# Retention layer of a six-sublayer decoder on one core: head selection accumulated onto the cross product in two alternating banks, the norm in two fused steps, small copies on ScalarE

## The chip, the core and the metric

The kernel runs on one core of one Trainium2 chip. A core has TensorE (PE, matrix products into the eight banks of PSUM), VectorE (DVE), ScalarE (ACT), GpSimd (POOL) and the queue engine SyncE (SP). Every engine runs its own list of instructions in order, and they wait for each other by semaphores that the program counts by hand. The metric is the device time of one execution in microseconds (us), as the median of several runs.

## The reference

The program is a decoder of two blocks with three sublayers each; after each sublayer x = layernorm(x + sublayer(x)). x is 16 tiles (the batch) of 128 positions by 128 channels, all in fp32. The changed sublayer is the fourth, a retention layer with 16 heads of 8 channels:

```python
qkv = x @ W_qkv
q, k, v = split_heads(...)                                  # (b, 16, 128, 8)
ret = jnp.einsum('bhtd,bhsd->bhts', q, k) * decay           # decay: causal gamma**(t-s), per head
inner = jnp.einsum('bhts,bhsd->bhtd', ret, v)
cross = jnp.einsum('bhtd,hde->bhte', q, past_kv) * inner_decay
r = inner + cross
mu, var = mean and variance of r over heads, positions and channels of one batch entry
yn = (r - mu) * jax.lax.rsqrt(var + EPS)
out = yn * gn_weight (per head) + gn_bias (per head)
x = _layernorm(x + out)
```

Before it stands a soft mixture of experts, whose last stage is called combine in the kernel; after it a cross attention (xa1) and a feed-forward layer with weights rounded to 8 bits.

## The kernel before, in words

One tile is one batch entry: 128 partitions by 128 columns. Each engine has a function `retention(j, par)` that issues its part of one iteration t = 2j + par. The iterations are software-pipelined by hand: iteration t takes steps of tile t+2 (load, transpose, projections), t+1 (scores), t (values), t-1 (group norm) and t-2 (layer norm). The order inside `retention` is the order in which the engine works; nothing reorders it. Iterations -2 to 1 and 12 to 17 are written out, and 2 to 11 are a loop of two iterations per turn.

The steps of one tile on TensorE are, by their lines: transpose of x (L1671, into bank 1), projections of q, k and v (L1689 to L1691, bank 0), cross product of q with the block-diagonal past_kv (L1683, bank 0), scores of the sixteen heads (L1661, eight matmul instructions into banks 2 to 5), products of the decayed scores with v (L1703, bank 6: four heads lie one above the other, padded to 32 rows), and the head selection (L1677): with the matrix `sel8` it gathers the heads' 8 rows from the copied bank 6 and turns them back to positions by channels, into bank 7. Two matmuls with a constant 1/128 (L1694, L1708) sum a per-partition mean, and later a per-partition second moment, over the partitions.

VectorE multiplies the scores by the decay in two halves (L1212), copies v into its padded form `vpad` (L1254), adds head selection and cross product into `gr` (L1222), takes its statistics (L1224, L1227), forms the second moment around the common mean (L1243, L1245, L1247), adds epsilon (L1257), and, an iteration later, normalises (L1231), multiplies by the group weight (L1233), adds the residual `xr` (L916) and does the layer norm (L919, L924, L931). ScalarE copies out of PSUM: x transposed (L844), the cross product (L849), q and k (L856), the value products (L861). GpSimd copies x in (L531), raises to the power -0.5 (L400 and L554), adds the group bias to x (L544) and expands q with the head mask into the score operand `qexp` (L550). Between its iterations 1 and 2 GpSimd does one all-reduce (L566) for the weights of the last layer.

The head selection of tile t-1 waits for the copied value products and for `r_ve` of tile t-2, that is until VectorE has read the last value of the old tile from bank 7, which has one buffer:

```python
pe.wait_ge(r_po, t)
if not (num(t) and t < 2):
    pe.wait_ge(r_ve, t - 1)
for r in range(4):
    ins = MM(bank[:, 7, 32 * r:32 * r + 32], rpo[:, 1 - par, r, :], sel8[:, :], start=True, stop=True)
ins.then_inc(r_sel, 1)
```

At the stage's end the iterations 15 to 17 are interleaved with the first steps of xa1 and with the rounding of the last layer's weights on VectorE (`fake_quant`).

## Time and profile before

| | |
|---|---|
| median of 3 runs | 1098.24 us (1097.62 to 1107.17) |
| the profiled execution's own time | 1098.36 us |
| span of its trace | 1096.6 us |
| TensorE matmuls busy | 859.3 us (78%) |
| TensorE weight loads busy | 529.0 us (48%) |
| VectorE busy | 787.7 us (72%) |
| ScalarE busy | 502.2 us (46%) |
| GpSimd busy | 549.7 us (50%) |
| mean granted TensorE clock | 0.894 of full speed |

The span runs from the first to the last recorded instruction, and 1.8 us of the execution lie around it. Busy shares are averages over stages of different kind; the retention layer is the stretch from about 772 to 917 us, and only its own rows tell what limits it. The granted clock has two levels, full speed (2.4 GHz) and half of it; a mean between them says how the time was shared.

### The profile page before, as it was taken

What the parts mean: (1) busy time and instruction counts of PE and PEld (TensorE: products, weight loads), DVE (VectorE), ACT (ScalarE), POOL (GpSimd) and SP (SyncE); (2) the same over time, 40 slices, a digit from 0 to 9 for tenths busy, and PEclk for the clock granted to TensorE, in tenths of its full rate; (3) what the DMA queues carried; (4) which work ended last, traced back from release to release, by engine and by line L of the source; (5) the groups of instructions that cost most, each with busy time, mean ns of one, the idle gap of its engine ahead of it and who ended that gap; (6) DMA issues with size and microseconds to landing.
All of it is one profiled execution on the core that took longest, in us unless ns stands there. A gap on an engine that the chain in (4) does not pass through costs nothing.

```text
span 1096.6 us, 16166 instructions
## 1 busy us (share of the span) xinstructions
PE 859.3 (78%) x5467; PEld 529.0 (48%) x5482; DVE 787.7 (72%) x1249; ACT 502.2 (46%) x854; POOL 549.7 (50%) x448
## 2 busy tenths in 40 slices
PE   6957898885799995677776677998767866999876
PEld 2312343332566663233232226998545644777554
DVE  1456988997689993888888843987657767488723
ACT  2656675751467672544544422111212214477731
POOL 0009988980123322698989873775234422133322
PEclk9977999998699997889889867999979867799998
DMA  5000000001100000000000032011000000000001
GB/s 129 13 1 0 1 0 1 0 1 39 24 17 13 17 4 1 0 0 1 1 0 1 1 83 71 1 46 30 2 1 0 1 5 5 5 9 9 2 1 39
DMA packets 22883, 15.76 MB, mean 14 GB/s; under 512 B 8763, under 2 KB 19231, under 8 KB 22703
## 3 DMA queue, kind: packets, MB, share of 16 engines
q1 hardware_dynamic: 21436, 13.02, 4.4%
q10 hardware_dynamic: 1398, 2.12, 0.7%
q8 instruction: 27, 0.44, 0.2%
q14 instruction: 22, 0.18, 0.1%
HBM read 14.08 MB, written 1.05 MB: 14 GB/s over the span
## 4 chain that ended last, share of the span: by engine, by line
PE 36%; DVE 30%; issue 15%; POOL 11%; ACT 5%; DMA 1%; DVEq 1%; ACTq 1%; POOLq 0%; another core or an unknown queue 0%; SPq 0%
PE bank L1567 6%; POOL slots L468 4%; DVE arena L986 4%; DVE arena L1045 3%; PE bank L1338 3%; PE bank L1646 3%; DVE slotsT L986 2%; DVE mxn L1132 2%; PE bank L1431 2%; PE bank L1384 2%; DVE spare L986 2%; PE bank L1498 2%; DVE arena L1047 2%; PE bank L1638 2%; POOL slots L520 2%
## 5 line engine op out<-in xcount | busy, mean ns | idle before, releaser
L1567 PE MATMUL bank<-slots,X 128*128 128x512 f32 x128 | 83.3, 811 | 58.5 <-POOL slots L468 58.5
L398 POOL TENSOR_SCALAR lnve<-lnmv 128x1 f32<-128x1 f32 (+1 forms) x72 | 21.4, 297 | 205.3 <-DVE lnmv L924 198.6
L413 POOL TENSOR_TENSOR arena<-slots,arena 128x2048 f32<-128x2048 f32 x16 | 72.0, 4525 | 94.7 <-ACT slots L664 94.7
L451 POOL TENSOR_TENSOR arena<-arena,hm 128x480 f32<-128x480 f32 x32 | 31.6, 988 | 145.7 <-ACT arena L735 145.7
L1045 DVE TENSOR_REDUCE arena<-bank 128x8 f32<-128x960 f32 x64 | 73.8, 1153 | 28.7 <-PE bank L1431 20.3
L986 DVE TENSOR_TENSOR_SCAN arena<-bank,arena 128x1024 f32<-128x1024 f32 x32 | 71.3, 2271 | 25.1 <-ACT bank L677 15.1
L677 ACT ACTIVATE bank<-arena 128x508 f32<-128x508 f32 (+1 forms) x128 | 83.0, 685 | 8.7 <-DVE arena L986 3.5
L714 ACT COPY arena<-bank 120x512 f32<-120x512 f32 x128 | 69.9, 606 | 31.8 <-PE bank L1450 31.4
L1567 PEld LDWEIGHTS bank<-slots,X 128*128 128x128 f32 x128 | 31.6, 258 | 107.5 <-POOL slots L468 69.5
L473 POOL TENSOR_TENSOR arena<-slotsT,mxp 128x2048 f32<-128x2048 f32 x16 | 72.3, 4519 | 7.6 <-DVE mxp L1122 7.6
L1047 DVE TENSOR_TENSOR arena<-bank,arena 128x960 f32<-128x960 f32 x64 | 74.1, 1158 | 2.2
L468 POOL TENSOR_TENSOR slots<-slots,rD 128x2048 f32<-128x2048 f32 x16 | 58.2, 3639 | 29.1 <-DVE rD L1134 29.1
L1450 PE MATMUL bank<-ident,arena 128*120 128x128 f32 x512 | 71.0, 284 | 0.4 <-ACT arena L714 0.4
L931 DVE TENSOR_SCALAR X<-lny,lnmv,lnrs 128x128 f32<-128x128 f32 (+1 forms) x80 | 54.3, 691 | 21.6 <-POOL lnrs L400 21.4
L1542 PE MATMUL bank<-phiT,xT 128*128 128x512 f32 x128 | 67.6, 610 | 1.9 <-ACT xT L778 1.6
L1384 PE MATMUL bank<-arena,ident 128*128 128x512 f32 x128 | 65.5, 637 | 1.4 <-DVE arena L986 1.4
L664 ACT COPY slots<-bank 128x512 f32<-128x512 f32 x64 | 37.5, 586 | 55.4 <-PE bank L1374 43.4
L1450 PEld LDWEIGHTS bank<-ident,arena 128*120 128x120 f32 x512 | 60.3, 147 | 1.6 <-issue 0.8
L1126 DVE TENSOR_TENSOR slots<-bank,mxn 128x1024 f32<-128x1024 f32 x32 | 39.0, 1220 | 29.0 <-PE bank L1567 28.9
L1646 PE MATMUL bank<-phiT,slotsT 128*128 128x128 f32 x512 | 59.8, 275 | 0.0
L1646 PEld LDWEIGHTS bank<-phiT,slotsT 128*128 128x128 f32 x512 | 58.4, 192 | 0.0
L834 ACT COPY slotsT<-bank 128x512 f32<-128x512 f32 x32 | 17.4, 589 | 76.6 <-PE bank L1638 76.6
(254 smaller groups left out, 2158.5 us busy)
## 6 DMA issues: line engine op xcount, KB each, us to landing
rC<-in_ctx SPq DMA_DIRECT2D x32, 60.0 KB, 1.8
arena<-in_x SPq DMA_DIRECT2D x4, 256.0 KB, 3.7
arena<-in_c_decay SPq DMA_DIRECT2D x1, 1024.0 KB, 4.8
out<-X SPq DMA_DIRECT2D x4, 256.0 KB, 2.3
rC<-in_mask_Bx1xSxS_ik SPq DMA_DIRECT2D x16, 60.0 KB, 1.9
arena<-in_L_attn_conv_w ACTq DMA_DIRECT2D x1, 512.0 KB, 5.3
arena<-in_L_attn_W_in ACTq DMA_DIRECT2D x1, 256.0 KB, 3.7
arena<-in_L_ffn_W_fc SPq DMA_DIRECT2D x1, 256.0 KB, 2.9
```

The source lines that it names most:

```text
L413: pool.tensor_tensor(hb[(2 * q + c) % 4].rearrange("p (s n) -> p s n", s=4), Bb[:, q % 2, :].rearrange("p (s n) -> p s n", s=4), mid(dtx_a ...
L468: pool.tensor_tensor(v, v, bc(rD[:, t % 2, :].unsqueeze(2), PS), ALU.mult).then_inc(e_Dn, 1)
L473: pool.tensor_tensor(EC[:, t, :].rearrange("p (n s) -> p n s", s=PS), lgc[:, t % 2, :].rearrange("p (n s) -> p n s", s=PS), mid(mxp[:, t % ...
L677: ins = A(bank[:, 2 * hf + i, :].rearrange("p (j n) -> p j n", j=GT)[:, :, 1:P], dt_all[:, c, ds(GW * g, GW)].rearrange("p (j n) -> p j n" ...
L714: act.copy(pT[0:SK, par, 4 * r:4 * r + 4, :], bank[0:SK, 6 + r % 2, :].rearrange("p (h n) -> p h n", h=4)).then_inc(a_ptc, 1)
L986: dve.tensor_tensor_scan(h, bank[:, 2 * hf:2 * hf + 2, :].rearrange("p b n -> p (b n)"), h, 0.0, ALU.mult, ALU.add).then_inc(m_h, 1)
L1045: RED(m.rearrange("p b h n -> p b (h n)"), s, AX.X, ALU.max).then_inc(a_max, 1)
L1047: TT(sc[:, par, 8 * hf:8 * hf + 8, :].rearrange("p (b h) n -> p b h n", b=2), s, m.to_broadcast([P, 2, 4, SK]), ALU.subtract).then_inc(a_s ...
L1384: ins = MM(bank[:, 4 + c, :], I, hb[(2 * q + c) % 4][:, GW * n:GW * n + GW], start=False, stop=(q == 3 and n == 3))
L1450: ins = pe.transpose(bank[0:SK, 6 + r % 2, P * i:P * i + P], sc[:, par, 4 * r + i, :], I)
L1567: ins = MM(bank[:, ACC[b], :], X[:, t, :], slots[:, t % 2, 512 * b:512 * b + 512], start=(t == 0), stop=(t == NT - 1), skip_group_check=True)
L1646: ins = MM(bank[:, 4 + par, 0:D], slotsT[:, par, c, :], Yt[:, c, :], start=(c == 0), stop=(c == EC_N - 1))
```

## The change

Head selection and cross product now end in one bank. The cross product of tile t is written to bank 7 or 1, alternately (`RB`), and starts the accumulation; the four selection matmuls add onto it. The sum `gr`, the copied cross product `crs` and their two instructions go. The transpose of x moves from bank 1 to the free columns of bank 0. The statistics are taken from the bank. The norm is done in two fused steps: (r - mu) * weight as soon as the mean is there, into `gt1`, and, an iteration later, `gt1` * rstd + `xr`, straight into the layer norm's input. The copies of v and of the mean, and the add of epsilon, move from VectorE to ScalarE. The order of the steps changes on TensorE and VectorE.

```diff
+        epsc = sm[:, 96:97]
+        RB = (7, 1)
...
# ScalarE
                 if ok(t + 2):
                     act.wait_ge(r_tr, t + 3)
...
-                    act.copy(xT[:, par, 0:P], bank[:, 1, 0:P]).then_inc(r_xT, 1)
-                if ok(t + 1):
-                    act.wait_ge(r_cr, t + 2)
...
-                    act.copy(crs[:, 1 - par, :], bank[:, 0, 3 * P:4 * P]).then_inc(r_crc, 1)
...
+                    act.copy(xT[:, par, 0:P], bank[:, 0, 3 * P:4 * P]).then_inc(r_xT, 1)
...
+                if ok(t - 1):
+                    act.wait_ge(r_m1, t)
+                    act.copy(gsc[:, 1 - par, 0:1], bank[:, RB[1 - par], P:P + 1]).then_inc(r_mu, 1)
+                if ok(t + 2):
+                    if not (num(t) and t < 0):
+                        act.wait_ge(r_pv, t + 1)
+                    act.copy(vpad[:, par, :, 0:HD], bank[:, 0, 2 * P:3 * P].rearrange("p (h n) -> p h n", h=NH)).then_inc(r_v, 1)
...
+                if ok(t - 1):
+                    act.wait_ge(r_m2, t)
+                    A(gsc[:, 1 - par, 2:3], bank[:, RB[1 - par], P + 1:P + 2], ACT.Identity, bias=epsc).then_inc(r_ve, 1)
...
# VectorE
+                if ok(t + 1):
+                    decayed(t + 1, q, 0)
+                if ok(t - 2):
+                    dve.wait_ge(r_rs, t - 1)
+                    dve.wait_ge(r_xr, t - 1)
+                    dve.wait_ge(r_a, t - 1)
+                    STT(lny[:, par, 0, :], gt1[:, par, :], gsc[:, par, 3:4], xr[:, par, :], ALU.mult, ALU.add).then_inc(lny_s, 1)
+                    ln_moments(LN_RET + t - 2, par, lny[:, par, 0, :], 1)
                 if ok(t - 1):
-
                     dve.wait_ge(r_sel, t)
-                    dve.wait_ge(r_crc, t)
-                    TT(gr[:, q, :], bank[:, 7, 0:D], crs[:, q, :], ALU.add).then_inc(r_r, 1)
...
+                    dve.bn_stats(gst[:, q, :], bank[:, RB[1 - par], 0:D]).then_inc(r_d, 1)
...
                 if ok(t + 1):
                     decayed(t + 1, q, 1)
...
-                    dve.tensor_copy(vpad[:, par, :, 0:HD], bank[:, 0, 2 * P:3 * P].rearrange("p (h n) -> p h n", h=NH)).then_inc(r_v, 1)
                 if ok(t - 1):
-                    dve.wait_ge(r_m2, t)
-                    TS(gsc[:, q, 2:3], bank[:, 7, P + 1:P + 2], LN_EPS, None, ALU.add).then_inc(r_ve, 1)
+                    dve.wait_ge(r_mu, t)
+                    STT(gt1[:, q, :].rearrange("p (h e) -> p h e", e=HD), bank[:, RB[1 - par], 0:D].rearrange("p (h e) -> p h e", e=HD),
+                        gsc[:, q, 0:1], bc(gnw.unsqueeze(2), HD), ALU.subtract, ALU.mult).then_inc(r_a, 1)
...
# TensorE
+                if ok(t + 1):
+                    pe.wait_ge(r_qk, t + 2)
+                    scores(t + 1, 1 - par)
                 if ok(t + 2):
                     pe.wait_ge(r_xs, t + 3)
                     if not (num(t) and t < -1):
-                        pe.wait_ge(r_xT, t + 2)
-                    pe.transpose(bank[:, 1, 0:P], xs[:, par, :], I).then_inc(r_tr, 1)
+                        pe.wait_ge(r_qk, t + 2)
+                        pe.wait_ge(r_v, t + 2)
+                    pe.transpose(bank[:, 0, 3 * P:4 * P], xs[:, par, :], I).then_inc(r_tr, 1)
                 if ok(t - 1):
                     pe.wait_ge(r_po, t)
+                    for r in range(4):
+                        ins = MM(bank[:, RB[1 - par], 32 * r:32 * r + 32], rpo[:, 1 - par, r, :], sel8[:, :], start=False, stop=True, skip_group_check=True)
+                    ins.then_inc(r_sel, 1)
+                if ok(t):
                     if not (num(t) and t < 2):
                         pe.wait_ge(r_ve, t - 1)
...
+                    MM(bank[:, RB[par], 0:D], qkT[:, par, 0:P], kvbd, start=True, stop=False, skip_group_check=True).then_inc(r_cr, 1)
...
                 if ok(t - 1):
                     pe.wait_ge(r_v2, t)
+                    pe.wait_ge(r_a, t)
```

The last lines but one are the order of TensorE's work. One iteration of it (13, written out behind the loop) stands here, before: transpose, selection, cross product, scores, three projections, first mean, values, second mean.

```order
L1671 MATMUL bank<-ident,xs 128x128
L1677 MATMUL bank<-sel,arena 128x32 x4
L1683 MATMUL bank<-arena 128x128
L1661 MATMUL bank<-arena 128x512 x4
L1689 MATMUL bank<-xT,arena 128x128
L1690 MATMUL bank<-xT,arena 128x128
L1691 MATMUL bank<-arena,xT 128x128
L1694 MATMUL bank<-arena,mean_w 128x1
L1703 MATMUL bank<-arena 32x128 x16
L1708 MATMUL bank<-arena,mean_w 128x1
```

The same iteration of TensorE after; lines of the changed kernel are numbered up to ten lower.

```order
L1653 MATMUL bank<-arena 128x512 x4
L1667 MATMUL bank<-ident,xs 128x128
L1671 MATMUL bank<-sel,arena 128x32 x4
L1676 MATMUL bank<-arena 128x128
L1679 MATMUL bank<-xT,arena 128x128
L1680 MATMUL bank<-xT,arena 128x128
L1681 MATMUL bank<-arena,xT 128x128
L1684 MATMUL bank<-arena,mean_w 128x1
L1692 MATMUL bank<-arena 32x128 x16
L1698 MATMUL bank<-arena,mean_w 128x1
```

The scores have gone from the fourth place to the first, ahead of transpose and selection, and the cross product is that of an older tile.

On VectorE the same iteration reads before, from the layer norm's bn_aggr to the next tile's sum:

```order
L924 BN_AGGR lnmv<-lnst 128x2
L1212 TENSOR_TENSOR arena<-bank,arena 128x1024
L1243 COPY arena<-bank 128x1
L1245 TENSOR_TENSOR arena<-arena 128x1
L1247 TENSOR_SCALAR arena<-arena 128x1
L1212 TENSOR_TENSOR arena<-bank,arena 128x1024
L1254 COPY arena<-bank 128x16x8
L1257 TENSOR_SCALAR arena<-bank 128x1
L931 TENSOR_SCALAR X<-lny,lnmv,lnrs 128x128
L1222 TENSOR_TENSOR arena<-bank,arena 128x128
```

And VectorE's whole iteration after:

```order
L1221 TENSOR_TENSOR arena<-bank,arena 128x1024
L1233 SCALAR_TENSOR_TENSOR lny<-arena,xr 128x128
L928 BN_STATS lnst<-lny 128x6
L933 BN_AGGR lnmv<-lnst 128x2
L1237 BN_STATS arena<-bank 128x6
L1240 BN_AGGR arena<-arena 128x2
L1221 TENSOR_TENSOR arena<-bank,arena 128x1024
L1245 SCALAR_TENSOR_TENSOR arena<-bank,arena 128x128
L1247 TENSOR_TENSOR arena<-arena 128x1
L1249 TENSOR_SCALAR arena<-arena 128x1
L940 TENSOR_SCALAR X<-lny,lnmv,lnrs 128x128
```

The first decay multiply now stands ahead of the norms, the layer norm's input ahead of the statistics of the younger tile, and the value that the second mean needs comes after the second multiply instead of before it.

## Rows read from the trace of the kernel before

**Rows 1.** Timeline, TensorE's score blocks of tiles 5 and 15: start us, us, engine, line, operation.

```profile
810.35 1.14 PE L1661 MATMUL bank<-arena 32*128 32x512 f32 x8
...
881.23 1.74 PE L1661 MATMUL bank<-arena 32*128 32x512 f32 x8
```

**Rows 2.** Timeline of a beat; brackets: idle before it, and what ended that.

```profile
843.80 0.38 PE L1708 MATMUL bank<-arena,mean_w 128*128 128x1 f32 x2 [1.12 <-DVE arena L1247]
...
844.04 0.31 PE L1671 MATMUL bank<-ident,xs 128*128 128x128 f32 x1
...
845.28 1.05 PE L1677 MATMUL bank<-sel,arena 128*128 128x32 f32 x8 [0.93 <-DVE arena L1257]
...
846.37 0.29 DVE L1222 TENSOR_TENSOR arena<-bank,arena 128x128 f32<-128x128 f32 x1 [0.98 <-PE bank L1677]
...
846.70 0.29 DVE L1224 BATCH_NORM_STATS2 arena<-arena 128x6 f32<-128x128 f32 x1
...
847.15 0.18 DVE L1227 BATCH_NORM_AGGREGATE arena<-arena 128x2 f32<-128x6 f32 x1 [0.16 <-DVE arena L1224]
847.25 0.32 DVE L1231 TENSOR_SCALAR arena<-arena 128x128 f32<-128x128 f32 x1
...
850.22 0.16 DVE L1245 TENSOR_TENSOR arena<-arena 128x1 f32<-128x1 f32 x1
...
850.42 0.27 DVE L1247 TENSOR_SCALAR arena<-arena 128x1 f32<-128x1 f32 x1
850.61 1.21 DVE L1212 TENSOR_TENSOR arena<-bank,arena 128x1024 f32<-128x1024 f32 x1
...
850.75 0.38 PE L1708 MATMUL bank<-arena,mean_w 128*128 128x1 f32 x2 [1.04 <-DVE arena L1247]
...
851.36 0.33 PE L1671 MATMUL bank<-ident,xs 128*128 128x128 f32 x1 [0.24 <-issue]
851.74 0.28 DVE L1254 COPY arena<-bank 128x128 f32<-128x128 f32 x1
...
852.14 1.08 PE L1677 MATMUL bank<-sel,arena 128*128 128x32 f32 x8 [0.45 <-DVE arena L1257]
```

**Rows 3.** Busy time by stretch: PE, PEld, DVE, ACT, POOL, then clock, DMA share, GB/s.

```profile
810.35:881.23 70.88, 56.02 (x611) 40.99 (x610) 54.84 (x161) 14.45 (x39) 29.53 (x58) 0.90 0.00 0
```

**Rows 4.** Timeline, a score block and the decay multiply behind it.

```profile
781.79 1.14 PE L1661 MATMUL bank<-arena 32*128 32x512 f32 x8
...
782.97 1.23 DVE L1212 TENSOR_TENSOR arena<-bank,arena 128x1024 f32<-128x1024 f32 x1 [0.42 <-PE bank L1661]
```

**Rows 5.** Groups of ScalarE by line: busy us, mean ns, idle before.

```profile
L734 ACT ACTIVATE arena<-bank,ab 128x128 f32<-128x128 f32 x32 | 11.7, 367 | 3.4 <-PE bank L1481 3.4
```

**Rows 6.** Timeline, the cross product of tile 1, at the stage's start.

```profile
776.37 0.46 PE L1683 MATMUL bank<-arena 128*128 128x128 f32 x2 [1.76 <-DVE arena L1254]
```

**Rows 7.** Timeline behind GpSimd's all-reduce.

```profile
800.72 0.25 POOL L398 TENSOR_SCALAR lnve<-lnmv 128x1 f32<-128x1 f32 x1 [6.74 <-issue]
...
803.21 2.09 PE L1661 MATMUL bank<-arena 32*128 32x512 f32 x8 [7.73 <-POOL arena L550]
```

**Rows 8.** Timeline of the stage's end.

```profile
887.45 0.52 POOL L432 COPY xs<-X 128x128 f32<-128x128 f32 x2
...
912.76 0.59 PE L1708 MATMUL bank<-arena,mean_w 128*128 128x1 f32 x2 [1.51 <-DVE arena L1247]
...
913.62 0.58 POOL L554 TENSOR_TENSOR arena<-arena,mhalf 128x1 f32<-128x1 f32 x1 [0.39 <-DVE arena L1257]
...
915.73 0.18 DVE L924 BATCH_NORM_AGGREGATE lnmv<-lnst 128x2 f32<-128x6 f32 x1 [0.16 <-DVE lnst L919]
```

**Rows 9.** Timeline, from a layer norm's bn_aggr to GpSimd's expansion of q.

```profile
841.72 0.18 DVE L924 BATCH_NORM_AGGREGATE lnmv<-lnst 128x2 f32<-128x6 f32 x1 [0.16 <-DVE lnst L919]
...
842.17 0.22 POOL L398 TENSOR_SCALAR lnve<-lnmv 128x1 f32<-128x1 f32 x1 [3.09 <-DVE lnmv L924]
...
843.38 1.04 POOL L550 TENSOR_TENSOR arena<-arena,hm 128x512 f32<-128x512 f32 x1
```

More of the change, by code:

```diff
@@ L842, in retention @@
                     if not (num(t) and t < 0):
[L843 to L850 removed]
+                        act.wait_ge(r_qkv, t + 2)
+                    act.copy(xT[:, par, 0:P], bank[:, 0, 3 * P:4 * P]).then_inc(r_xT, 1)
                     act.wait_ge(r_qkv, t + 3)
@@ L1238, in retention @@
-                if ok(t + 1):
-                    decayed(t + 1, q, 0)
-                if ok(t - 1):
-                    dve.wait_ge(r_m1, t)
-                    dve.tensor_copy(gsc[:, q, 0:1], bank[:, 7, P:P + 1]).then_inc(r_d, 1)
-                    dve.wait_ge(r_d, 3 * t - 1)
-                    TT(gsc[:, q, 1:2], gmv[:, q, 0:1], gsc[:, q, 0:1], ALU.subtract).then_inc(r_d, 1)
-                    dve.wait_ge(r_d, 3 * t)
-                    TS(gmv[:, q, 0:1], gsc[:, q, 1:2], gsc[:, q, 1:2], gmv[:, q, 1:2], ALU.mult, ALU.add).then_inc(r_v2, 1)
@@ L1248, in retention @@
                 if ok(t + 1):
                     decayed(t + 1, q, 1)
-                if ok(t + 2):
-                    dve.wait_ge(r_qk, t + 3)
-                    if not (num(t) and t < 0):
-                        dve.wait_ge(r_pv, t + 1)
-                    dve.tensor_copy(vpad[:, par, :, 0:HD], bank[:, 0, 2 * P:3 * P].rearrange("p (h n) -> p h n", h=NH)).then_inc(r_v, 1)
-                if ok(t - 1):
-                    dve.wait_ge(r_m2, t)
-                    TS(gsc[:, q, 2:3], bank[:, 7, P + 1:P + 2], LN_EPS, None, ALU.add).then_inc(r_ve, 1)
+                if ok(t - 1):
+                    dve.wait_ge(r_mu, t)
+                    STT(gt1[:, q, :].rearrange("p (h e) -> p h e", e=HD), bank[:, RB[1 - par], 0:D].rearrange("p (h e) -> p h e", e=HD),
+                        gsc[:, q, 0:1], bc(gnw.unsqueeze(2), HD), ALU.subtract, ALU.mult).then_inc(r_a, 1)
+                    TT(gsc[:, q, 1:2], gmv[:, q, 0:1], gsc[:, q, 0:1], ALU.subtract).then_inc(r_d, 1)
+                    dve.wait_ge(r_d, 2 * t)
+                    TS(gmv[:, q, 0:1], gsc[:, q, 1:2], gsc[:, q, 1:2], gmv[:, q, 1:2], ALU.mult, ALU.add).then_inc(r_v2, 1)
@@ L1669, in retention @@
                     if not (num(t) and t < -1):
-                        pe.wait_ge(r_xT, t + 2)
-                    pe.transpose(bank[:, 1, 0:P], xs[:, par, :], I).then_inc(r_tr, 1)
+                        pe.wait_ge(r_qk, t + 2)
+                        pe.wait_ge(r_v, t + 2)
+                    pe.transpose(bank[:, 0, 3 * P:4 * P], xs[:, par, :], I).then_inc(r_tr, 1)
                 if ok(t - 1):
                     pe.wait_ge(r_po, t)
+                    for r in range(4):
+                        ins = MM(bank[:, RB[1 - par], 32 * r:32 * r + 32], rpo[:, 1 - par, r, :], sel8[:, :], start=False, stop=True, skip_group_check=True)
+                    ins.then_inc(r_sel, 1)
+                if ok(t):
                     if not (num(t) and t < 2):
                         pe.wait_ge(r_ve, t - 1)
-                    for r in range(4):
-                        ins = MM(bank[:, 7, 32 * r:32 * r + 32], rpo[:, 1 - par, r, :], sel8[:, :], start=True, stop=True)
-                    ins.then_inc(r_sel, 1)
-                if ok(t + 1):
-                    pe.wait_ge(r_qk, t + 2)
-                    pe.wait_ge(r_v, t + 2)
-                    MM(bank[:, 0, 3 * P:4 * P], qkT[:, 1 - par, 0:P], kvbd, start=True, stop=True).then_inc(r_cr, 1)
-                    scores(t + 1, 1 - par)
+                    MM(bank[:, RB[par], 0:D], qkT[:, par, 0:P], kvbd, start=True, stop=False, skip_group_check=True).then_inc(r_cr, 1)
                 if ok(t + 2):
                     pe.wait_ge(r_xT, t + 3)
-                    if not (num(t) and t < -1):
-                        pe.wait_ge(r_crc, t + 2)
                     MM(bank[:, 0, 0:P], wqkv[:, 0:D], xT[:, par, 0:P], start=True, stop=True)
@@ L1693, in retention @@
                     pe.wait_ge(r_mv, t)
-                    MM(bank[:, 7, P:P + 1], mean_w[:, :], gmv[:, 1 - par, 0:1], start=True, stop=True).then_inc(r_m1, 1)
+                    MM(bank[:, RB[1 - par], P:P + 1], mean_w[:, :], gmv[:, 1 - par, 0:1], start=True, stop=True, skip_group_check=True).then_inc(r_m1, 1)
                 if ok(t):
@@ L1707, in retention @@
                     pe.wait_ge(r_v2, t)
-                    MM(bank[:, 7, P + 1:P + 2], mean_w[:, :], gmv[:, 1 - par, 0:1], start=True, stop=True).then_inc(r_m2, 1)
+                    pe.wait_ge(r_a, t)
+                    MM(bank[:, RB[1 - par], P + 1:P + 2], mean_w[:, :], gmv[:, 1 - par, 0:1], start=True, stop=True, skip_group_check=True).then_inc(r_m2, 1)
             pe.wait_ge(c_ca, 2 * NT)
@@ L1726, in _ @@
             at(retention, NT)
+            pe.wait_ge(r_a, NT)
             pe.wait_ge(r_ve, NT)
```

29 lines of the change are left out of this document (7 added, 22 removed).

## The prediction

> **What bounds the kernel now.** The change touches only the retention layer, so I read that stage alone, in the order of time. Tiles are numbered by t; for one tile I call the sixteen-head score matmuls S (L1661), the transpose of x X (L1671), the q, k, v projections Q (L1689 to L1691), the value products V (L1703), the head selection E (L1677), the cross product C (L1683), and the two partition means M1 (L1694) and M2 (L1708). On VectorE, D0 and D1 are the two decay multiplies (L1212).
>
> From tile 5 on, the stage runs in a steady beat: S of tile 5 starts at 810.35 and S of tile 15 at 881.23, so ten tiles take 70.88 us [rows 1]. In the timeline of one beat [rows 2], E starts at 845.28 and the next E at 852.14, 6.86 us later. VectorE (DVE) starts at 846.37, as soon as E is done, and then has work in an unbroken string until its add of epsilon (L1257), for which the next E waits ("0.45 <-DVE arena L1257"). So the beat is a ring: about 5.7 us of DVE work, a handover, and 1.06 us of E. TensorE waits about 1.04 us before M2, for DVE's L1247, and 0.45 us before E. Over the ten tiles TensorE is busy 56.02 us and DVE 54.84 us of 70.88 us; ScalarE has only 14.45 us of work and GpSimd 29.53 us [rows 3]. That makes ScalarE the place with room, and the DVE string the thing to shorten.
>
> **The change part by part.** *Work taken from DVE.* Per tile the sum of inner and cross (L1222, 0.29 us), the copy of v (L1254, 0.28 us), the copy of a mean and the add of epsilon (small ops; the nearest row, L1245, has 0.16 us) go, and the three 128x128 steps L1231, L1233 and L916 become two fused ones [rows 2]. That is 0.29 + 0.28 + 2 x 0.16 + 0.32 = 1.21 us less DVE work per tile. This would be the gain only if DVE stayed the ring's only member. It doesn't: the new order makes another ring, and I cost that one.
>
> *The new ring.* In TensorE's new order S comes first and M2 last, and M2 now also waits for the fused subtract-and-scale, which stands after D1. On DVE, D0 is now first. So S of one tile releases D0; then DVE does the second half of the norm of tile t-2 (one fused op, bn_stats, bn_aggr), the statistics of tile t-1 straight from the bank, D1, and the fused op with two small ones; then M2, and behind it the next S. Step by step, start to start:
> S to D0 1.18 (781.79 to 782.97; D0 starts only when the whole block is through) [rows 4]; D0 1.13 (as 850.61 to 851.74); fused op 0.32 (as L1231; the fused form is not in this stage, and I take the nearest op of its size, with 0.29 and 0.45 as ends); bn_stats 0.45 and bn_aggr 0.10 (846.70, 847.15, 847.25), both twice, 1.10; D1 1.13; fused op 0.32; the small subtract 0.20 (850.22 to 850.42); the last small op to M2 0.33 (850.42 to 850.75); M2 to TensorE's next op 0.24 (843.80 to 844.04) [rows 2]. The sum is 5.95 us. Where the loop turns, the step after M2 took 0.61 us instead of 0.24 (850.75 to 851.36) [rows 2]; before, that hid in the wait for DVE, now it is in the ring. Three of the ten tiles have it: 1.1 us. Ten tiles: 59.5 + 1.1 = 60.6 us.
>
> What hides the rest: E and C now run behind S while DVE does D0; the statistics want E's end, which is 1.14 + 0.31 + 1.05 = 2.5 us after S, and DVE comes to them 3.2 us after S, so 0.7 us of cover. The mean's copy on ScalarE must be there when D1 is through, 4.95 us after S; M1 can go 3.9 us after S and takes some 0.3, and the copy takes less than the 0.37 us of the larger ScalarE op L734 [rows 5], so with handovers about 0.3 us of cover. The copy of v is on ScalarE after V and is wanted by the next X only. If any of these covers fails, the ring grows by what is missing, one for one.
>
> *TensorE's clock.* Over these ten tiles the granted clock was 0.90 [rows 3], so a fifth of the time, 14 us, was at 1.2 GHz and the rest at 2.4 GHz. Halving TensorE's time in those 14 us leaves 49 us of work at the high level, 4.9 us a tile, and so 9.8 us at the low level. The old beat had room: ten beats of 6.86 would be 68.6, so the low stretches cost about 2.3 us. The new beat has less room. With the same share at the low level, 12 us, the cost lies between nothing (the clock stays up) and 12 x (1 - 5.95/9.8) = 4.7 us; I take 3.0, since the stretches are short and the old cost is the nearer row. So the ten tiles take 63.6 us: 7.3 us less.
>
> *Ahead of the beat.* At the start TensorE waited 1.76 us for DVE's copy of v before C and S of tile 1 [rows 6]. S no longer stands behind C nor behind that copy. Ends: nothing, or 1.76; I take 0.6, since S must still wait for GpSimd's expansion of q. GpSimd is then taken by its all-reduce for the last layer's weights and comes back to the layer norms at 800.72, so all that follows waits for it [rows 7]; the hole stays, 0.6 us earlier. The first S behind it (803.21, at the low clock, 2.09 us) to S of tile 5 took 7.14 us; before, DVE used S's time for older work, afterwards D0 waits for S: 2.11 + 1.13 + 0.87 + 0.55 + 1.13 + 0.85 + 0.61 = 7.25, 0.1 us lost.
>
> *Behind the beat.* Here the new order loses. Before, GpSimd's first copy of x for the next layer started 887.45 - 881.23 = 6.22 us after S of tile 15 [rows 1, 8], since the value for its power op came from DVE right after D1. Afterwards that value comes after D1, the fused op, M2 and a ScalarE op: S 1.78, D0 1.13, the norm's second half 0.87, the statistics 0.55, D1 1.13, then 0.85 to M2, M2 0.38, ScalarE 0.30, power 0.62, together 7.61: 1.4 us later. Then, behind the first weight rounding on DVE, the norm's second half of tile 13 stands ahead of the statistics of tile 14, on which M1 waits: 0.87 instead of the 0.33 of L1222, 0.55 us later. In the last pass that delay comes once more, but M2 no longer has the old norm steps in front of it and from M2 to bn_aggr (912.76 to 915.73, 2.97 us [rows 8]) two 128x128 ops go; together 0.4 us earlier.
>
> *The ScalarE ops.* The add of epsilon on ScalarE isn't in the trace. Its ends are nothing and the 0.367 us of the nearest op of that kind, L734 [rows 5]; I take 0.25, and only the end of the stage pays for it. The Trainium skill ("ScalarE: Activation LUTs", section Rules for kernel authors) says that add and multiply belong on VectorE, not ScalarE, and gives an op with a pointer as bias about 280 ns plus 0.83 ns per element. By that figure the sum would be 0.03 us higher; the rule is about the op by itself, and the rows above show DVE full and ScalarE four fifths empty, so I don't follow it here.
>
> **Sum.** Against the profiled execution's 1098.36 us (span 1096.6; the median of the runs is 1098.24, the same): -0.6 + 0.1 - 7.3 + 1.4 + 0.55 - 0.4 = -6.25, so 1092.1 us.
>
> **The rivals.** *The clock stays up.* Then the low stretches cost nothing: 1089.1 us; with loop turns that hide as well, and the end of the stage unharmed, 1086.6. For it: TensorE is busy in a larger share of each beat. Against it: the clock fell in this stage although TensorE was busy 79% of the time [rows 3]. The Trainium skill ("TensorE: Matmul & The Clock Gate", Part 1) says that the throttled state is the default and that activity releases it, which would favour this case; the trace here shows a fall in a busy stage, so I give it a sixth.
>
> *The wait only moves.* GpSimd's expansion of q (L550) must be done before the next S, and its queue first takes the norm of tile t-2, which waits for DVE's bn_aggr. From S: 1.18 + 1.13 + 0.32 + 0.45 + 0.18 = 3.26 to the end of bn_aggr, 0.27 to GpSimd, 1.21 from its norm to the expansion (842.17 to 843.38) and 1.04 of expansion [rows 9]: 5.8 us, 0.2 us under the ring. If ScalarE's or GpSimd's steps are each some tenths longer, this closes the ring at 6.5 to 6.9 and the loop gains 0 to 4 us, while the end still loses: 1095 to 1099.5 us.
>
> *Slower: TensorE becomes the ring at 1.2 GHz.* S, on which D0 now waits, doubles, and all of TensorE's 4.9 us is in line with M2 at its end. Each us at the low level then costs 1 - 5.95/9.8 = 0.39 us. From about 24 us at the low level (against 14 now) the 6 us are gone; with half of the loop there, the loop takes 75.3 us and the kernel 1104. For it: the low clock at the stage's end, where S of tile 15 took 1.74 us [rows 1]. Against it: TensorE idles less, not more.
>
> *The head selection adds nothing to the cross product's bank as meant, or the two banks don't alternate:* then E would wait for the old tile's readers, as now; the price is inside the second rival.
>
> **How the numbers follow.** Forecast 0.60 (own range 1089.5 to 1095.5); clock stays up 0.17; wait moves 0.17; TensorE slow 0.06. A run of this kernel can be told from no change at about 1%, 11 us: below 1087.3 lies most of the best end of the clock case and a little of the forecast's, 0.09; above 1109.2 only the far end of the slow case, 0.04. The range leaves one in ten out on either side: 1088 to 1099.5.
>
> **What would show it.** The beat S to S near 6.1 instead of 6.9 us; DVE idle about 0.7 us ahead of D0, released by S; TensorE idle ahead of M2 only; no idle ahead of the statistics or the fused op. If DVE waits for ScalarE's mean, or S for GpSimd, the second rival holds. The forecast is wrong if the granted clock in the stage moves by a tenth either way, or if the first x copy of the next layer isn't later against S of tile 15.

## The result, and the profile after

| | before | after |
|---|---|---|
| median of 20 runs each, same chip | 1099.32 us | 1106.37 us |
| lowest to highest | 1095.67 to 1107.17 | 1102.03 to 1117.15 |
| profiled execution (span) | 1098.36 (1096.6) | 1111.66 (1109.9) |
| mean granted clock of TensorE | 0.894 | 0.872 |

The ratio is 1.0069, with a 95% interval of 1.0047 to 1.0092: the changed kernel is 0.7% slower. The forecast was 1092.1 us and its range ended at 1099.5; it was wrong. The profiled execution of after is one of its slower ones, so stretches of it overstate the median's loss of 7 us; its span is 13.3 us longer.

The line of busy times on the page of after says little; VectorE has 10.6 us less work, as meant, and TensorE 19.4 us more although it issues as many matmuls:

```profile
PE 878.7 (79%) x5467; PEld 544.0 (49%) x5482; DVE 777.1 (70%) x1169; ACT 506.6 (46%) x886; POOL 549.3 (49%) x449
```

The stretch from the score block of tile 5 to that of tile 15 answers to [rows 3]. First the ten tiles, then five single beats (columns as there; the clock is the third number from the end):

```profile
813.76:890.41 76.65, 68.94 (x611) 52.05 (x611) 50.29 (x110) 16.73 (x59) 29.56 (x59) 0.69 0.00 1
...
827.74:836.23 8.49, 8.37 (x62) 6.28 (x62) 5.14 (x11) 1.37 (x7) 2.99 (x6) 0.51 0.00 0
836.23:843.05 6.82, 4.96 (x63) 3.65 (x62) 4.81 (x11) 2.29 (x8) 2.96 (x6) 0.98 0.01 2
843.05:851.68 8.63, 8.51 (x62) 6.42 (x62) 5.13 (x11) 1.27 (x5) 2.99 (x6) 0.50 0.00 0
851.68:860.40 8.72, 8.44 (x62) 6.28 (x62) 5.13 (x11) 1.74 (x8) 3.00 (x6) 0.53 0.00 0
860.40:867.04 6.64, 5.01 (x62) 3.77 (x62) 4.88 (x11) 1.80 (x7) 2.95 (x6) 0.98 0.00 0
```

There are two kinds of beat. At the low clock TensorE is busy nearly all of 8.5 to 8.7 us, and it is the bound. At the high clock it has 4.96 us of work in 6.82 us, so something else is the bound there. The ten tiles take 76.65 us instead of 70.88, at a clock of 0.69 instead of 0.90.

What the high beats wait for stands in the timeline of one of them; it answers to L1245, L1247 and L1708 in [rows 2]:

```profile
839.97 1.23 DVE L1221 TENSOR_TENSOR arena<-bank,arena 128x1024 f32<-128x1024 f32 x1
...
840.95 1.04 POOL L550 TENSOR_TENSOR arena<-arena,hm 128x512 f32<-128x512 f32 x1
841.11 0.34 DVE L1245 SCALAR_TENSOR_TENSOR arena<-bank,arena 128x128 f32<-128x128 f32 x1
841.37 0.64 DVE L1247 TENSOR_TENSOR arena<-arena 128x1 f32<-128x1 f32 x1
...
842.04 0.27 DVE L1249 TENSOR_SCALAR arena<-arena 128x1 f32<-128x1 f32 x1
...
842.37 0.38 PE L1698 MATMUL bank<-arena,mean_w 128*128 128x1 f32 x2 [0.87 <-DVE arena L1249]
```

The subtract of one column, L1247, lasts 0.64 us; the same subtract lasted 0.16 us before. It ends at 842.01, GpSimd's multiply L550 at 841.99. Over the ten tiles its mean went from 176 to 805 ns (first row before, third row after; the second row is the first decay multiply's wait for the scores, the path that was forecast, with 2.0 us a beat instead of 0.7):

```profile
L1245 DVE TENSOR_TENSOR arena<-arena 128x1 f32<-128x1 f32 x10 | 1.8, 176 | 0.3
...
L1221 DVE TENSOR_TENSOR arena<-bank,arena 128x1024 f32<-128x1024 f32 x20 | 24.4, 1222 | 19.9 <-PE bank L1653 19.9
L1247 DVE TENSOR_TENSOR arena<-arena 128x1 f32<-128x1 f32 x10 | 8.0, 805 | 0.0
```

In the loop of the kernel before, the same pair came in the other order: the subtract started first, by 0.06 to 0.42 us in all ten tiles. In the first row below it started at 843.25, and L550 at 843.38 ([rows 9]). One place of that trace, at the stage's start, has L550 first by 0.01 us (second and third row):

```profile
843.25 0.19 DVE L1245 TENSOR_TENSOR arena<-arena 128x1 f32<-128x1 f32 x1
...
784.28 1.04 POOL L550 TENSOR_TENSOR arena<-arena,hm 128x512 f32<-128x512 f32 x1 [3.39 <-ACT arena L856]
784.29 1.05 DVE L1245 TENSOR_TENSOR arena<-arena 128x1 f32<-128x1 f32 x1
```

The new order puts the subtract 0.1 to 0.4 us behind the start of L550 in every beat of the loop (0.08 at 818.92, 0.42 in the rows above). The Trainium skill has the rule ("SBUF — State Buffer", section Who interferes with whom): a VectorE instruction with two inputs in SBUF and a GpSimd instruction that reads SBUF take one shared port in turn, whichever comes second is blocked until the first is through, and a VectorE instruction with at most one such input, outside its two-port modes, is not. The rows above agree, 0.64 and 1.05 us against 0.16 to 0.19. Two instructions that take one of their two tensors from PSUM aren't held: the new kernel's L1245 runs beside L550 in 0.34 us, and the old loop's second decay multiply, issued at 850.61 with L550 at work from 850.28, takes its usual 1.21 us ([rows 2]).

At the stage's end, first the pass behind tile 15's scores with the next layer's first x copy, then the last bn_aggr (compare [rows 8]):

```profile
895.57 1.93 PE L1692 MATMUL bank<-arena 128*32 128x128 f32 x32
...
897.43 0.59 PE L1698 MATMUL bank<-arena,mean_w 128*128 128x1 f32 x2
...
898.89 0.52 POOL L432 COPY xs<-X 128x128 f32<-128x128 f32 x2
...
927.26 0.18 DVE L933 BATCH_NORM_AGGREGATE lnmv<-lnst 128x2 f32<-128x6 f32 x1
```

S(15), the score block of tile 15, starts at 890.41, so the first x copy comes 8.48 us behind it; M2 has to wait for the value products, which take 1.93 us at the low clock.

### The profile page after: what moved, and what is told of

The parts are those of the page before. It is cut to its first block, busy times and chain, and to the rows that moved or that the text cites. A ratio compares the mean times of both kernels' runs of the same rounds, so it can differ in the third digit from the quotient of the medians.

```text
span 1109.9 us, 16022 instructions
## 1 busy us (share of the span) xinstructions
PE 878.7 (79%) x5467; PEld 544.0 (49%) x5482; DVE 777.1 (70%) x1169; ACT 506.6 (46%) x886; POOL 549.3 (49%) x449
## 3 DMA queue, kind: packets, MB, share of 16 engines
HBM read 14.08 MB, written 1.05 MB: 14 GB/s over the span
## 4 chain that ended last, share of the span: by engine, by line
PE 39%; DVE 28%; issue 14%; POOL 11%; ACT 5%; DMA 1%; ACTq 1%; DVEq 0%; POOLq 0%; another core or an unknown queue 0%; SPq 0%
PE bank L1559 5%; POOL slots L468 4%; DVE arena L995 4%; DVE arena L1054 3%; PE bank L1330 3%; PE bank L1638 3%; DVE slotsT L995 2%; DVE mxn L1141 2%; PE bank L1423 2%; PE bank L1376 2%; PE bank L1490 2%; DVE spare L995 2%; DVE arena L1056 2%; PE bank L1653 2%; PE bank L1751 2%
## 5 line engine op out<-in xcount | busy, mean ns | idle before, releaser
L1221 DVE TENSOR_TENSOR arena<-bank,arena 128x1024 f32<-128x1024 f32 x32 | 38.9, 1220 | 29.4 <-PE bank L1653 29.4
```

## The experiments

Theory: two losses ate the gain. The subtract is held up by GpSimd's multiply, and the beat so lengthened leaves TensorE idle and its clock low, at which TensorE itself bounds the beat. Rivals: the new order of steps is the loss; the clock alone is; the copies on ScalarE are. The experiments were timed in three groups, each beside the kernel before, whose medians were 1098.51, 1099.23 and 1099.40 us; ratios are to these. After was not timed again, so differences from it go by its 1106.37 us. Clocks and beats come from one profiled execution of each kernel. E, S, D0 and so on are the prediction's letters.

**The subtract with one tensor input.** After, with the mean as a per-partition scalar operand:

```diff
-                    TT(gsc[:, q, 1:2], gmv[:, q, 0:1], gsc[:, q, 0:1], ALU.subtract).then_inc(r_d, 1)
+                    TS(gsc[:, q, 1:2], gmv[:, q, 0:1], gsc[:, q, 0:1], None, ALU.subtract).then_inc(r_d, 1)
```

> One instruction differs from the changed kernel: the small subtract behind the fused norm step on VectorE (L1247, mean minus common mean, 128x1) takes its second operand as a per-partition scalar instead of as a second tensor. In the changed kernel it lasted 0.76 us in the mean instead of 0.16, and ended when GpSimd's expansion of q (L550) ended. Theory 'port': a two-tensor op of VectorE stands still while GpSimd works on SBUF; then the op falls back to about 0.2 us, the beats at the high clock from 6.65 to about 6.1 us, and the kernel gains 2 to 5 us against the changed one (1106). Rival 'it waits for something else of its own': the op keeps its 0.7 us and the time stays at 1106 within 2 us.

Measured: 1096.06 us, 10.3 less than after, where 2 to 5 were expected; ratio to before 0.9977 (0.994 to 1.0014). (The held subtract's mean over the ten tiles of after is 0.805 us, not 0.76.) The high beats are 5.98 to 6.08 us, 6.4 where the loop turns, and the clock in the ten tiles is 0.85:

```profile
810.52:877.32 66.80, 58.03 (x612) 43.42 (x611) 44.48 (x110) 17.70 (x61) 29.43 (x59) 0.85 0.00 0
```

The subtract starts inside L550 as in after, and lasts 0.20 us there and on average:

```profile
829.69 1.04 POOL L550 TENSOR_TENSOR arena<-arena,hm 128x512 f32<-128x512 f32 x1
...
830.05 0.20 DVE L1247 TENSOR_SCALAR arena<-arena 128x1 f32<-128x1 f32 x1
```
```profile
L1247 DVE TENSOR_SCALAR arena<-arena 128x1 f32<-128x1 f32 x10 | 2.0, 204 | 0.0
```

So it is the form with two tensors that is held. The clock rose as well, from 0.69 to 0.85, so this run doesn't tell the price of the hold from that of the clock; the fillers below do.

**L550 cut in two.** After, with the subtract as it is and GpSimd's multiply as two of half the size:

```diff
-                    pool.tensor_tensor(qexp[:, par, :, :], mid(qkT[:, par, 0:P], 4), bc(hm4[:, :].unsqueeze(2), P),
+                    pool.tensor_tensor(qexp[:, par, 0:2, :], mid(qkT[:, par, 0:P], 2), bc(hm4[:, 0:2].unsqueeze(2), P), ALU.mult)
+                    pool.tensor_tensor(qexp[:, par, 2:4, :], mid(qkT[:, par, 0:P], 2), bc(hm4[:, 2:4].unsqueeze(2), P),
                                        ALU.mult).then_inc(r_qe, 1)
```

> The changed kernel with GpSimd's expansion of q split into two multiplies of half the size, nothing else. Theory (the two-tensor subtract on VectorE can't finish while one GpSimd multiply runs, and is let go at that instruction's end): the subtract ends at the end of one of the halves, its mean falls from 0.755 us to 0.3 to 0.5, the high-clock beats from 6.8 to 6.4 to 6.6 us, time 1100 to 1105 us. Rival (it waits for all that GpSimd has to do there, not for one instruction): its mean stays at 0.7 to 0.9 us and ends at the second half's end, time 1105 to 1109.

Measured: 1099.48 us, 6.9 less than after; ratio 0.9981 (0.9952 to 1.0011), with the clock in the ten tiles at 0.87. The subtract (L1248 here) ends with the half that runs when it is issued, 832.78 in the rows below, while the other half follows at once; its mean is 0.266 us, a little under what was expected. So it is the one instruction that holds it, not GpSimd's whole work there.

```profile
832.16 0.61 POOL L550 TENSOR_TENSOR arena<-arena,hm 128x256 f32<-128x256 f32 x1
...
832.51 0.27 DVE L1248 TENSOR_TENSOR arena<-arena 128x1 f32<-128x1 f32 x1
...
832.73 0.61 POOL L551 TENSOR_TENSOR arena<-arena,hm 128x256 f32<-128x256 f32 x1
```
```profile
L1248 DVE TENSOR_TENSOR arena<-arena 128x1 f32<-128x1 f32 x11 | 2.9, 266 | 0.0
```

**TensorE's idle time filled.** After, with matmuls whose result nothing reads, one of 128x256 ahead of M1's wait and two ahead of M2's; then only the one, then only the two:

```diff
+                if ok(t - 1) and ok(t):
+                    for _ in range(1):
+                        MM(bank[:, RB[par], 256:512], mean_w[:, :], wqkv[:, 0:256], start=False, stop=True, skip_group_check=True)
                 if ok(t - 1):
                     pe.wait_ge(r_mv, t)
...
+                if ok(t - 1) and ok(t):
+                    for _ in range(2):
+                        MM(bank[:, RB[par], 256:512], mean_w[:, :], wqkv[:, 0:256], start=False, stop=True, skip_group_check=True)
                 if ok(t - 1):
                     pe.wait_ge(r_v2, t)
```

> The changed kernel with three extra matmuls per tile on TensorE (128x256, fp32, into columns of the banks that nobody reads): one ahead of the wait for the statistics (M1), two ahead of the wait of M2, where TensorE stood still 0.7 and 1.0 us at the high clock. Theory 'clock': the granted clock fell from 0.90 to 0.69 in the ten beats because the new order leaves TensorE less active; with the fillers the clock rises to 0.9 or more and the kernel falls to about 1100 although TensorE does more. Rival 'the fall has nothing to do with how much TensorE does': the clock stays near 0.7, the fillers come on top of the beats at the low clock (2.6 us each, six of them), and the time rises to about 1115 to 1122.

> The changed kernel with one idle matmul (128x256, into a free part of the bank) ahead of M1's wait alone. Theory (the clock follows what TensorE does in its idle time, and the gap ahead of M1 is the one that counts): the ten beats show a clock of 0.95 to 1.00, last 65 to 68 us, and the time is 1099 to 1102 us. Rival 1 (the gap ahead of M2 is the one that counts): the clock stays at 0.65 to 0.75, the ten beats at 75 to 78 us, the time at 1104 to 1108. Rival 2 (either filler alone does half): clock about 0.85, ten beats 70 to 72.

> The changed kernel with two idle matmuls (128x256) ahead of M2's wait alone. Theory (the gap ahead of M1 counts): the clock stays at 0.65 to 0.75, the ten beats at 75 to 78 us, the time at 1104 to 1108 us. Rival 1 (the gap ahead of M2 counts): clock 0.95 to 1.00, ten beats 65 to 68 us, time 1099 to 1102. Rival 2 (either half): clock about 0.85, ten beats 70 to 72 us.

Measured: 1101.27 us with both, 1100.46 with the first alone, 1101.01 with the second alone, each 5 to 6 less than after and none clear of the kernel before (ratios 1.0017, 0.998 and 1.0017). The ten tiles of the three, in that order:

```profile
819.45:885.64 66.19, 62.60 (x671) 45.50 (x670) 48.61 (x110) 18.12 (x60) 29.32 (x59) 1.00 0.00 0
```
```profile
815.08:884.70 69.62, 60.71 (x631) 45.25 (x630) 47.27 (x110) 17.61 (x61) 29.39 (x59) 0.87 0.00 0
```
```profile
811.79:878.02 66.23, 58.24 (x651) 43.26 (x651) 48.61 (x110) 18.12 (x60) 29.32 (x59) 1.00 0.00 0
```

With useless work in the gaps the clock stays at the high level, and ten beats take 66.2 us instead of 76.65, though the subtract is still held:

```profile
L1247 DVE TENSOR_TENSOR arena<-arena 128x1 f32<-128x1 f32 x10 | 6.9, 693 | 0.0
```

That row is of the run with the two. The two ahead of M2 do it alone, the one ahead of M1 in most beats (8.4 and 8.2 us remain in its first and last); the theory that only M1's gap counts fell. The profiled spans differ by 11.3 us (1109.9 and 1098.6 with the two), the medians by half of that, and the profiled run of after had a lower clock than most of its twenty (0.872; their median is 0.879). The fillers also cost something: behind GpSimd's all-reduce, where the clock is low, the beat from S(4) to S(5) is 9.42 us with the two and 10.32 with all three, against 8.80 in after.

**The same fillers in the kernel before** (two, ahead of M2's wait, into bank 1):

> The kernel before with two idle matmuls (128x256) ahead of M2's wait, into a part of a bank that nothing reads. Theory (idle time of TensorE costs the clock in the old loop too): the ten beats' clock goes from 0.90 to 0.97 to 1.00, the beats keep 6.8 to 6.9 us or lose up to 0.3 us, the ten beats take 67 to 70 us and the time is 1095 to 1098 us. Rival (in the old loop the clock is not what bounds; the fillers only lie ahead of M2 on the queue): ten beats 71 to 74 us, time 1099 to 1102.

Measured: 1098.90 us, ratio 0.9987 (0.9947 to 1.0027): no change. The ten tiles take 72.69 us at a clock of 0.91, as the rival had it (first row below); the fillers don't raise the clock here. It stood at 0.90 without them, although TensorE idles 2.06 us in a beat of 7.03 us there, at the high clock (second row, the kernel before):

```profile
806.87:879.56 72.69, 65.63 (x651) 47.21 (x650) 55.25 (x161) 14.65 (x39) 29.74 (x58) 0.91 0.00 0
...
825.63:832.66 7.03, 4.97 (x62) 3.64 (x61) 5.51 (x17) 1.49 (x4) 2.99 (x6) 1.00 0.00 0
```

The run with the one-tensor subtract idles 1.1 us in 6.05 and has 0.85. So the idle time of a beat alone doesn't order the kernels. That filling the gaps of the changed kernel raises its clock is shown; that idle time is what lowered it against the old loop is not, and what else decides stays open.

**The norm's second half ahead of D0.**

```diff
-                if ok(t + 1):
-                    decayed(t + 1, q, 0)
                 if ok(t - 2):
                     dve.wait_ge(r_rs, t - 1)
...
+                if ok(t + 1):
+                    decayed(t + 1, q, 0)
```

> The changed kernel with one block moved on VectorE: the second half of the norm of tile t-2 (fused op, bn_stats, bn_aggr) stands ahead of the first decay multiply instead of behind it, so it runs while TensorE does the scores. Theory 'ring' (S, D0, norm, statistics, D1, fused op, M2): 0.5 us less per beat at the high clock, since the block starts some 0.65 us after S when GpSimd's power is done and D0 follows it; beats at the low clock, where TensorE is busy without a break, stay. 2 to 4 us less than the changed kernel. Rival 'the clock alone sets the time': no change within 2 us.

Measured: 1096.58 us, 9.8 less than after, where 2 to 4 were expected; ratio 0.9966 (0.9919 to 1.0013), runs between 1091.44 and 1107.40. That is more than the ring's 0.5 us a beat; besides, the moved steps put the subtract clear of L550 in part of the beats (its mean is 0.52 us); the shortest beat is 5.70 us, and the profiled loop is still at a clock of 0.74 with ten tiles in 72.07 us.

**The old order of steps, with all the rest of the change:** TensorE X, E, C, S, Q, M1, V, M2; VectorE statistics, norm of t-2, D0, fused op with the small ones, D1.

```diff
# TensorE
-                if ok(t + 1):
-                    pe.wait_ge(r_qk, t + 2)
-                    scores(t + 1, 1 - par)
                 if ok(t + 2):
                     pe.wait_ge(r_xs, t + 3)
...
                     MM(bank[:, RB[par], 0:D], qkT[:, par, 0:P], kvbd, start=True, stop=False, skip_group_check=True).then_inc(r_cr, 1)
+                if ok(t + 1):
+                    pe.wait_ge(r_qk, t + 2)
+                    scores(t + 1, 1 - par)
# VectorE
-                if ok(t + 1):
-                    decayed(t + 1, q, 0)
-                if ok(t - 2):
-                    dve.wait_ge(r_rs, t - 1)
...
                     dve.bn_aggr(gmv[:, q, :], gst[:, q, :]).then_inc(r_mv, 1)
+                if ok(t - 2):
+                    dve.wait_ge(r_rs, t - 1)
...
                 if ok(t + 1):
-                    decayed(t + 1, q, 1)
+                    decayed(t + 1, q, 0)
...
+                if ok(t + 1):
+                    decayed(t + 1, q, 1)
```

> Two banks, the fused norm and the ScalarE copies of the changed kernel, but the order of the kernel before: on TensorE the scores stand behind selection and cross product again, on VectorE the statistics and the norm ahead of the first decay multiply, and the fused op between the two multiplies. Theory 'order': what made the change slow is the new order (the ring through S, D0 and M2, and the clock that goes with it); then the beats are 5.3 to 5.6 us, bound by VectorE's work, the granted clock is near that of before, and the time is 1085 to 1092. Rival 'parts': the ScalarE copies or the two banks cost it; then the time stays above 1100.

Measured: 1093.53 us, ratio 0.9943 (0.991 to 0.9975), just above the expected range. The ScalarE copies and the two banks are in this kernel, so they are not the loss. The subtract is held here too, and the beats are 6 to 7 us; only in the last two, where it isn't held, they are the expected 5.32 us:

```profile
L1245 DVE TENSOR_TENSOR arena<-arena 128x1 f32<-128x1 f32 x10 | 7.5, 746 | 0.0
```

**The old order and the one-tensor subtract.**

> The changed kernel with the old order of steps on TensorE and VectorE and the small subtract as a one-tensor form with a pointer operand, so both edits that each gained something alone. Theory (the stall of the subtract beside GpSimd and the order of steps are two separate losses): the subtract lasts 0.15 to 0.20 us in every tile, the ten beats take 54 to 58 us (the last beats of the old-order run, 5.32 us, in most tiles), and the time is 1083 to 1089 us, faster than both kernels by about 1 %. Rival (the granted clock takes it back: a shorter beat leaves TensorE less idle and it falls to the low level for longer): the subtract is short as well, but the loop's clock is under 0.80, the ten beats stay at 62 to 66 us and the time at 1092 to 1097.

Measured, in four runs: 1080.67 us, ratio 0.9802 (0.9738 to 0.9867), faster than both kernels and than expected. Every beat is 5.32 or 5.52 us:

```profile
814.19:867.99 53.80, 49.00 (x611) 36.48 (x610) 46.12 (x111) 16.05 (x59) 29.06 (x58) 1.00 0.00 0
```

TensorE is idle some 0.5 us of a beat, and its clock stays up. The beat's ring, in the timeline, is VectorE's string from the statistics to L1247 (here the step behind the subtract), M2, then X and E; the scores stand behind it and fill the time in which VectorE works toward M2, and D0 no longer waits for them. Of the string (first the two ends on VectorE, then TensorE):

```profile
830.16 0.30 DVE L1229 BATCH_NORM_STATS2 arena<-bank 128x6 f32<-128x128 f32 x1 [0.24 <-PE bank L1668]
...
833.53 0.27 DVE L1247 TENSOR_SCALAR arena<-arena 128x1 f32<-128x1 f32 x1
...
833.86 0.38 PE L1698 MATMUL bank<-arena,mean_w 128*128 128x1 f32 x2 [0.37 <-DVE arena L1247]
834.52 0.30 PE L1664 MATMUL bank<-ident,xs 128*128 128x128 f32 x1 [0.29 <-issue]
834.66 0.98 PE L1668 MATMUL bank<-sel,arena 128*128 128x32 f32 x8
...
835.67 0.30 DVE L1229 BATCH_NORM_STATS2 arena<-bank 128x6 f32<-128x128 f32 x1 [0.49 <-PE bank L1668]
```

**One engine's order alone,** with the one-tensor subtract: first TensorE's part of the diff above, then VectorE's.

> The changed kernel with the one-tensor subtract and the old order on TensorE alone; VectorE keeps the new order. Theory (the order gains only where the score block is off the ring, which needs both engines): the first decay multiply waits for scores that stand behind transpose, selection and cross product, so 0.3 + 1.05 + 0.4 us join the ring of 6.0: beats of 7.5 to 7.8 us, ten beats 75 to 78 us, time 1103 to 1107 us, slower than the kernel before. Rival (TensorE's order alone is the gain): beats of 5.3 to 5.6 us, ten beats 54 to 57, time 1081 to 1085.

> The changed kernel with the one-tensor subtract and the old order on VectorE alone; TensorE keeps the scores first. Theory (both orders are needed): the statistics wait for a selection that stands behind the scores, so about 1.1 us join the 5.32 us ring of the run with both: beats of 6.2 to 6.5 us at the high level, ten beats 62 to 68 us by the clock, time 1091 to 1097 us. Rival (VectorE's order alone is the gain): beats of 5.3 to 5.6 us, ten beats 54 to 57, time 1081 to 1085.

Measured: 1136.58 us, ratio 1.0334 (1.0306 to 1.0362), and 1108.12 us, ratio 1.0089 (1.0055 to 1.0123). Their ten tiles:

```profile
812.71:914.97 102.26, 88.94 (x611) 62.48 (x610) 44.01 (x110) 16.87 (x59) 29.12 (x58) 0.55 0.00 0
```
```profile
808.44:885.20 76.76, 64.54 (x611) 50.21 (x611) 45.38 (x111) 16.38 (x60) 29.31 (x59) 0.74 0.00 1
```

Neither engine's order gains alone, as the theory said, but both cost more than it gave. In the first, VectorE waits 54.0 us of the ten tiles for scores that stand behind E and C, and the clock is 0.55, which the expectation had left out: most beats are 10.58 us, at the low level throughout. In the second, the scores are first on TensorE and D1 last on VectorE, and the scores write where D1 reads:

```profile
863.23 1.14 PE L1653 MATMUL bank<-arena 32*128 32x512 f32 x8 [0.75 <-DVE arena L1221]
```

That wait was missing in the expectation too; its high beats are 7.0 us, not 6.2 to 6.5.

**One part alone: the small copies on ScalarE,** in the kernel before.

```diff
# ScalarE, behind the copy of q and k
+                    act.copy(gsc[:, 1 - par, 0:1], bank[:, 7, P:P + 1]).then_inc(r_d, 1)
...
+                    act.copy(vpad[:, par, :, 0:HD], bank[:, 0, 2 * P:3 * P].rearrange("p (h n) -> p h n", h=NH)).then_inc(r_v, 1)
# behind the copy of bank 6
+                    A(gsc[:, 1 - par, 2:3], bank[:, 7, P + 1:P + 2], ACT.Identity, bias=epsc).then_inc(r_ve, 1)
# VectorE
-                    dve.tensor_copy(gsc[:, q, 0:1], bank[:, 7, P:P + 1]).then_inc(r_d, 1)
...
-                    dve.tensor_copy(vpad[:, par, :, 0:HD], bank[:, 0, 2 * P:3 * P].rearrange("p (h n) -> p h n", h=NH)).then_inc(r_v, 1)
...
-                    TS(gsc[:, q, 2:3], bank[:, 7, P + 1:P + 2], LN_EPS, None, ALU.add).then_inc(r_ve, 1)
```

> The kernel before with one part of the change alone: the copy of v, the copy of the mean and the add of epsilon on ScalarE. Theory (this part alone shortens the old ring, since the selection then waits for a ScalarE op right behind the second mean and no longer for VectorE's second decay multiply and copy): beats of 6.1 to 6.4 us instead of 6.9, ten beats 61 to 66 us, time 1090 to 1094 us. Rival (the copies gain only together with the accumulation and the fused norm): beats of 6.7 to 6.9 us, ten beats 68 to 71 us, time 1096 to 1099.

Measured: 1097.18 us, ratio 0.9983 (0.9954 to 1.0012), not the 1090 to 1094 of the theory. The ring is shorter, as it had it: a beat at the high clock is 6.15 to 6.34 us instead of 6.9. But part of most beats is at the low clock, and they take 7.1:

```profile
811.94:881.08 69.14, 60.63 (x610) 43.81 (x610) 52.53 (x132) 18.13 (x69) 29.43 (x58) 0.82 0.00 0
...
839.39:845.73 6.34, 4.97 (x62) 3.65 (x62) 5.28 (x14) 1.89 (x7) 2.95 (x6) 1.00 0.00 0
845.73:852.78 7.05, 6.56 (x63) 4.78 (x62) 5.11 (x14) 1.77 (x7) 3.00 (x6) 0.76 0.00 0
```

Of some 6 us that the shorter high beats would give in ten tiles, 1.7 are left.

## Why the prediction was wrong

The step that failed is the prediction's sum for the ten tiles, 63.6 us against 76.65 in the profiled run, and in it two terms. At the high clock the path that it costed was the right one.

*The small subtract, 0.20 us in the ring.* It was taken from the rows of the old loop, where it starts ahead of GpSimd's multiply. Where it falls in the new order wasn't asked. It lasted 0.805 us on average. In the runs with fillers, whose clock was 1.00, ten beats with the held subtract take 66.2 us instead of the 60.6 of the ring, 5.6 us more. Of these the subtract itself makes 4.9, ten times 0.69 - 0.20 us; the rest isn't traced. The old trace had the case once, 1.05 us for one column; the prediction didn't look for it. With this term put right by another form of the instruction, the rest of the ring held: 5.98 to 6.08 us against the forecast's 5.95, 6.4 where the loop turns against 6.32.

*The low clock, 3.0 us.* In the profiled run it cost 76.65 - 66.2 = 10.4 us. The clock was 0.69, so 31% of full speed was missing and some 47 us were at the low level, against the 12 us assumed. This is the prediction's third rival, to which it gave 0.06: TensorE becomes the ring at 1.2 GHz. Its figures, a loop of 75.3 us and 1104 us in all, came near the measured 76.65 and 1106.37, in part by luck: it had the loop too short at the high clock (60.6 us instead of 66.2) and a us at the low level too dear. That price was 0.39 us per us, from beats of 5.95 and 9.8; with the measured beats, 6.62 us with the fillers and about 8.5 at the low level, it is 1 - 6.62/8.5 = 0.22, and 47 x 0.22 = 10.4. The argument against the rival, that TensorE idles less in the new beat, was barely true, 1.86 us of 6.82 at the high clock against 2.06 of 7.03 before, since the subtract holds M2 and M1 waits 0.69 us for the statistics; and it didn't keep the clock up. The 1.1 us of the forecast's beat came with the one-tensor subtract, and the clock with it went to 0.85. That filling the gaps raises the clock to 1.00 is shown; why the new loop's clock is so far below the old one's, at nearly the same idle time, is not. The first rival's hope, that the clock would stay up by itself, came true only in the run with the old order and the one-tensor subtract, where 0.5 us are idle. The Trainium skill describes a like case ("TensorE: Matmul & The Clock Gate", section A second HAM failure mode: psum-queue depth-cycling): in a kernel that cycles through PSUM banks, short idle times between groups of matmuls make the clock swing. The rows of after agree, 0.69 with 1.86 us idle and 1.00 with fillers; the old loop, at 0.90 with 2.06 us idle, doesn't fit a rule by the idle time alone. The prediction had named its sign of being wrong, a clock that moves by a tenth; it moved by two.

*The small terms.* Ahead of the beat, 0.6 us were to be gained: S(0) to S(4) is 30.83 us after and 30.72 before. GpSimd's all-reduce sets it, and GpSimd comes back to the layer norms 28.23 us after S(0) in both; the wait that was removed stood in its shadow. S(4) to S(5) lost 1.66 us instead of 0.1, at a clock of 0.59. The first x copy of the next layer came 8.48 us after S(15) instead of the forecast's 7.61 (before: 6.22), since the value products, at the low clock, take 1.93 us and hold M2. The two late passes were as forecast: the one behind the first weight rounding 0.57 us later (0.55), the last 0.5 us earlier (0.4). The handovers to ScalarE held: the copy of the mean lasts 0.16 us, the add of epsilon 0.27 against the 0.25 taken; VectorE waited for the mean 3.2 us in ten tiles, in the low beats. The second rival, GpSimd closing the ring by being late, isn't what happened, as no score block of the ten tiles waits for L550: GpSimd hurt by being busy beside VectorE.

*The sum of the profiled pair.* Start of the stage 1.64 us later, from work ahead of the change (S(0) lies anywhere from 769 to 777 us in the other runs); up to S(4) 0.1; S(4) to S(5) 1.7; ten tiles 5.8; from S(15) to the stage's last bn_aggr 2.35; the rest 1.8, which isn't traced to a cause: together 13.3. In the twenty runs of after the time goes roughly with the mean clock (0.890 in the fastest, 1102.03 us; 0.871 in the slowest, 1117.15).

*Where the gain lay.* The forecast's ring was also not the best that the change allowed. Two edits give the loss back and more, and nearly add up: the subtract's form is worth 10.3 us from after (1096.06), the old order 12.8 (1093.53), both 25.7 (1080.67).

## What to carry to other kernels

When an edit moves an instruction, look at what the other engines do at its new place, and for the one time in the old trace where the two met: among rows of 0.16 us one of 1.05 told it all. Write tiny VectorE steps between two SBUF columns so that one of them is a scalar operand wherever GpSimd works on the same beat. Cost a shorter ring at both clock levels of TensorE. Spare matmuls where TensorE would wait are worth a run but are no rule: they gave 5 us in the changed kernel and nothing in the old one. Of the loops here without them, the one that left TensorE least idle, 0.5 us a beat, was the one that kept its clock at 1.00.

## What was not expected of the hardware

A two-tensor subtract of one column per partition lasts 0.15 us alone and up to 1.05 us beside a GpSimd multiply of 128x512; when it starts behind that multiply it ends within 0.02 us of its end, or of its half's. A subtract with one tensor and a pointer scalar in SBUF lasts 0.20 us in the same place.

Useless matmuls made a kernel faster by 5 us, and moving the score block on one engine alone took the loop's clock to 0.55. The same TensorE work of 4.9 us a tile went at clocks of 0.55, 0.69, 0.74, 0.82, 0.85, 0.90 and 1.00, each in one profiled execution, with nothing but the beat around it changed. Why the old loop, with as much idle time as the new one, kept 0.90 is not settled.
